# A fused transformer step on one core: gathers issued ahead of stores, half-array products in one run, nine weight loads in one run

### Which function is being tuned?

```python
h = _L0_tok_ref(x, L0_tok_W)                  # patches -> tokens
h = jnp.concatenate([h, txt], axis=1)
h = h + _L0_attn_ref(_layernorm(h), ...)      # 12 heads, rope, causal, a sink column
h = h + _L0_ffn_ref(_layernorm(h), ...)       # 16 experts, top 2 of them for each token
h = h + _L1_attn_ref(_layernorm(h), ...)
h = h + _L1_ffn_ref(_layernorm(h), ...)       # 8 experts, top 1

def _L0_ffn_ref(x, Wr, W1, b1, W2, b2):
    probs = softmax(einsum('bld,ed->ble', x, Wr))
    top_p, top_idx = jax.lax.top_k(probs, 2)
    # for each expert e, weighted by its gate:
    #   gelu(x @ W1[e] + b1[e]) @ W2[e] + b2[e]      192 -> 768 -> 192
    return x + y
```

### Which lines change?

There are five parts.
- POOL issues the gather of block j+3 ahead of the store of block j.
- `hidden_block` does all half-array products of a block first and then all full-array ones. The sums of a bank begin with the first half-array product of that bank.
- SP asks for the nine later second weights in one run, after the last `ln_rows` store and the attention's last `oT_ps`, ahead of the first weights of block 3.
- In the drain, `divide` of the last sample and the last two residuals move ahead of routing steps, and the last step of `locate` becomes a function of its own, `spread`, that comes later.
- PE's `keep_warm` calls of the drain have other numbers and places.

```diff
@@ SP
             sp.wait_ge(oT_ps, B)
+            for e in range(EARLY_W2, E0):
+                load_second(e)
             for j in range(NW1, NBLK):
...
-                if EARLY_W2 + j - NW1 < E0:
-                    load_second(EARLY_W2 + j - NW1)
@@ POOL
             for j in range(NBLK):
-                store(j)
                 if j + 3 < NBLK:
                     fetch(j + 3)
+                store(j)
@@ DVE, the end of attention(0)
                 residual(6)
+                divide(B - 1)
                 if l == 0:
                     locate(0)
-                divide(B - 1)
                 second_norm(6)
-                if l == 0:
-                    choose(1)
-                    name_picks(1)
                 residual(7)
                 residual(8)
                 if l == 0:
-                    locate(1)
+                    choose(1)
                 second_norm(7)
                 second_norm(8)
                 if l == 0:
+                    name_picks(1)
+                    locate(1)
+                    spread(0)
+                    spread(1)
                     choose(2)
                     name_picks(2)
                     locate(2)
+                    spread(2)
...
+            def spread(g):
+
+                lo, hi = BATCHES[g]
+                n, picks = hi - lo, slice(TOPK * lo, TOPK * hi)
                 tt(in_hot[:, picks, :], pos[:, picks].unsqueeze(2).to_broadcast([P, TOPK * n, S]),
                    iota[:, :].unsqueeze(1).to_broadcast([P, TOPK * n, S]), ALU.is_equal).then_inc(in_done, 1)
@@ PE, the end of attention(0)
                 if l == 0:
                     route0(range(4, 6))
-                    keep_warm(2, 7)
...
-                    keep_warm(4, 5, 128)
+                    keep_warm(2, 5, 128)
+                    route0(range(6, 7))
+                    keep_warm(13, 5, 128)
                     pe.wait_ge(pick_done, 2)
                     place_earlier(1, range(0, 4))
                     place(1)
-                    route0(range(6, 7))
-                    keep_warm(8, 5, 128)
...
-                    keep_warm(2, 2)
                     route0(range(7, NT))
                     place_earlier(2, range(4, 6))
-                    keep_warm(4, 2)
                     find_rows(0)
                     find_rows(1)
+                    keep_warm(2, 2)
                     place(2)
                     find_total()
-                    keep_warm(6, 2)
+                    keep_warm(5, 2)
                     find_rows(2)
@@ PE, hidden_block
                 for c in range(0, FC, 2):
-                    at = slice(c // 2 * S, c // 2 * S + S)
-                    for k in range(2):
-                        mm(bank[1 + 2 * p + k][:, at], w1a[w][:, (c + k) * P:(c + k + 1) * P], xs[p][:, 0, :], start=True,
-                           stop=False, skip_group_check=True)
                     for k in range(2):
                         low = slice(k * C1, (k + 1) * C1)
-                        ins = mm(bank[1 + 2 * p + k][:, at], w1b[w][low, c // 2 * P:(c // 2 + 1) * P], xs[p][low, 1, :],
-                                 start=False, stop=True, skip_group_check=True)
+                        mm(bank[1 + 2 * p + k][:, c // 2 * S:(c // 2 + 1) * S], w1b[w][low, c // 2 * P:(c // 2 + 1) * P],
+                           xs[p][low, 1, :], start=(c == 0), stop=False, skip_group_check=True)
+                for c in range(FC):
+                    ins = mm(bank[1 + 2 * p + c % 2][:, c // 2 * S:(c // 2 + 1) * S], w1a[w][:, c * P:(c + 1) * P], xs[p][:, 0, :],
+                             start=False, stop=True, skip_group_check=True)
                 ins.then_inc(hid_ps, 1)
```

### What does the profiler show before the change?

One profiled execution on the slowest core, in us unless ns is written; L12 is line 12 of the kernel. 1 busy time (PEld: TensorE's weight loads), 2 busy tenths in 40 slices (PEclk: granted clock), 3 DMA queues, 4 the chain that ended last, 5 costly groups with the idle time before them and its releaser, 6 DMA issues.

```text
span 807.8 us, 12346 instructions
## 1 busy us (share of the span) xinstructions
PE 605.4 (75%) x4855; PEld 449.1 (56%) x4863; DVE 161.9 (20%) x448; ACT 169.9 (21%) x529; POOL 149.7 (19%) x354
## 2 busy tenths in 40 slices
PE   8899999766647746756656764666556989999998
PEld 4577777455535635645544543555444746666556
DVE  3255546410100000000000000000000046664101
ACT  1344431121111111111111111111111224444140
POOL 2333331311221121121121111111111122221100
PEclk9999985875575565566665565555665799999599
DMA  7910010132232221121121121111210030000001
GB/s 212 349 74 3 2 28 22 30 130 70 81 130 70 86 92 45 43 72 48 54 63 47 41 64 59 42 41 42 70 50 15 16 83 2 3 2 2 0 1 42
DMA packets 25930, 47.00 MB, mean 58 GB/s; under 512 B 5817, under 2 KB 16263, under 8 KB 25746
## 3 DMA queue, kind: packets, MB, share of 16 engines
q1 hardware_dynamic: 22802, 38.87, 15.0%
q0 software_dynamic: 3072, 7.34, 3.2%
HBM read 41.11 MB, written 5.10 MB: 57 GB/s over the span
## 4 chain that ended last, share of the span: by engine, by line
PE 68%; DMA 12%; issue 7%; POOL 6%; DVE 4%; ACT 2%; DVEq 0%; POOLq 0%; SPq 0%; ACTq 0%
PE quad L1339 14%; DMA xg<-ln_rows,row_in 11%; PE bank L1312 10%; PE bank L1316 8%; PE bank L961 7%; PE quad L961 4%; POOL y_rows L454 4%; PE quad L1312 2%; PE bank L1145 2%; PE quad L1109 2%; PE quad L1134 2%; PE bank L1084 2%; PE bank L1300 2%; POOL tick L437 2%; PE bank L1152 1%
## 5 line engine op out<-in xcount | busy, mean ns | idle before, releaser
L1300 PE MATMUL bank<-ident,xg 128*128 128x128 f32 x32 | 14.9, 465 | 176.3 <-DMA xg<-ln_rows,row_in 176.3
L1339 PE MATMUL quad<-arena,hb 128*128 128x192 f32 (+1 forms) x384 | 115.8, 481 | 0.0
L1300 PEld LDWEIGHTS bank<-ident,xg 128*128 128x128 f32 x32 | 5.7, 179 | 188.1 <-DMA xg<-ln_rows,row_in 187.9
L1339 PEld LDWEIGHTS quad<-arena,hb 128*128 128x128 f32 x384 | 104.1, 297 | 6.4 <-issue 6.1
L916 DVE TENSOR_TENSOR ys<-quad,arena 128x192 f32<-128x192 f32 x32 | 11.4, 358 | 466.1 <-PE quad L1339 466.1
L1312 PE MATMUL bank<-xs,w1a 128*128 128x128 f32 x288 | 91.6, 455 | 1.5 <-issue 0.5
L437 POOL TENSOR_TENSOR tick<-tokn 1x1 f32<-1x1 f32 x64 | 14.6, 227 | 398.4 <-DVE ys L916 389.6
L1312 PEld LDWEIGHTS bank<-xs,w1a 128*128 128x128 f32 x288 | 68.1, 315 | 20.6 <-issue 20.0
L590 ACT ACTIVATE hb<-bank,w1a 128x128 f32<-128x128 f32 x144 | 44.5, 375 | 161.1 <-PE bank L1316 80.6
L1316 PE MATMUL bank<-xs,w1b 64*128 64x128 f32 x288 | 74.0, 487 | 0.0
L582 ACT COPY xs<-bank 128x256 f32<-128x256 f32 x32 | 12.0, 373 | 265.3 <-PE bank L1301 265.3
(11 more groups left out here) (231 smaller groups left out, 819.2 us busy)
## 6 DMA issues: line engine op xcount, KB each, us to landing
w1a<-in_w_dram SPq DMA_DIRECT2D x32, 387.0 KB
arena<-in_w_dram SPq DMA_DIRECT2D x16, 576.0 KB, 5.4
w1b<-in_w_dram SPq DMA_DIRECT2D x32, 192.0 KB
arena<-in_patchT_dram SPq DMA_DIRECT2D x6, 288.0 KB, 5.6
arena<-in_b_dram SPq DMA_DIRECT2D x1, 1536.0 KB, 9.4
arena<-y_rows SPq DMA_DIRECT2D x16, 96.0 KB, 2.0
out_dram<-h SPq DMA_DIRECT2D x8, 96.0 KB, 1.6
arena<-in_wtokT_dram SPq DMA_DIRECT2D x2, 288.0 KB, 4.3
```

The lines of the kernel that those rows point to most:

```text
L1300: nc.tensor.transpose(bank[0][:, 0:S], xg[j % 3][:, 0:P], ident[:, :])
L1339: ins = mm(bank[5 + p][:, 0:C], hb[p][:, c, :], w2, start=(c == 0), stop=(c == FC - 1))
```

### What were the times without the change?

| | |
|---|---|
| three runs | 806.18 us median, 800.66 to 808.04 |
| profiled execution | 809.62 us, span 807.8 us |
| PE busy, with a mean granted clock of 0.744 | 605.4 us, 75% of the span |
| PE weight loads (beside the products) | 449.1 us |
| DVE, ACT, POOL busy | 161.9, 169.9, 149.7 us |
| moved by DMA | 47.00 MB, 58 GB/s on average |

### What was expected?

The expert loop (483.4 of 807.8 us) was bound by PE waiting for gathers and working at a low clock; loop -300, second weights +1, drain -2 gave 505, a few low-clock turns 508 us; case range 490 to 540, overall 490 to 605.

### Did it help?

The kernel now needs 36.7% less time.

The changed kernel takes 510.3 us (508.6 to 512.5) against 807.1 us in the same session; the ratio is 0.633 with an interval of 0.628 to 0.638. The profiled execution has a span of 507.0 us, where the earlier trace rows come from one of 807.8. The forecast was 508.

A forecast was written before the change was run, and what follows sets the result against it.

The forecast's parts named there:

- The order on POOL hides the gather: Expert loop: gather issued ahead of the store; mean turn (P + G)/2, PE's turn P, down product to landing G, if P < G.
- under 35, in about half of the turns: Sign to look for: PE's wait for gathers in the expert loop falls from 176 us to under 35.
- The clock: Expert loop, largest and least certain term: high clock for nearly all of it, from 0.63 to over 0.9.
- the run of full-array products: Expert loop: hidden and down product in one full-array run, some 6.3 us at the low clock, were to raise the clock.
- low-clock rivals: Expert loop: clock hovers, half the turns low, 571 us, 15%; or clock stays low, 636 us, 11%.
- The loop's sum: Expert loop at the high clock: 6.3, fifteen turns 79.5, sixteen 92.8, then 2.1 and 2.5; 183 us against 483.3.
- the rival that I gave 8%: Expert loop: gathers land in 3.9 instead of 2.9 us beside the weights, adding 0.5 us a turn, 523 us; 8%.
- my 4.9: Expert loop: PE's own turn at the high clock, 4.9 us, and 5.3 in the second half.
- The 0.43 us that I added to every turn of the second half: Blocks 16 to 31: another 0.43 us between transpose and product, where PE reads the expert's number.
- The changes of mode: Hidden products: four fewer full/half-array changes a block, 0.19 us each, save 0.75 us at the high clock, 1.05 at the low.
- The second weights and the drain: Before the loop: nine weights in one run delay the first gather, +1 us; the drain's new order, -2 us.
- my upper bound, +4: Drain: +4 us if the clock stays low there and the thirteen dummy products end after rstd.

The follow-up runs named there:

- e9_dummies26: Kernel before the change, with 26 products of zeros put in PE's wait for the gather in 26 of 32 turns: 714.7 us against 809.2.
- e1_gather_only: Kernel before the change, with only POOL's order changed, fetch(j + 3) ahead of store(j): 526.9 us against 803.1.
- e2_run_only: Kernel before the change, with only the hidden products reordered, all half-array ones first, then all full-array ones: 731.5 us against 803.1.

### Why was the prediction right, point by point?

**The order on POOL hides the gather**: right. Two lines gave 276 us, and a turn that waits alternates with turns that don't, or wait less. 22 waits of 23.9 us in 31 turns against "under 35, in about half of the turns": the sum was right, the waits were more and shorter.

**The clock** was the term on which the sum hung, and its mechanism held: standstill lost it (e9_dummies26), its absence kept it (e1_gather_only). My reason for the high clock was half wrong. I put weight on the run of full-array products; the clock stayed at 0.97 without it. That run does raise the clock in a loop that still waits (e2_run_only), a gain that I had priced nowhere in the forecast, as it vanishes once the wait is gone. The low-clock rivals did not come about.

**The loop's sum**, 183 us, measured 184.8. Its terms were less exact than their sum. From the third first transpose (171.57) to the seventeenth (251.77) a turn was 5.73 us where I had 5.3: the gathers' landing went from 2.9 to 3.6 us, the rival that I gave 8%, and one turn had the 3.89 us wait behind DVE's write. From there to the last (338.86) it was 5.81 where I had 5.8. Against the slower landing, PE's own turn at the high clock was shorter than my 4.9: 4.8, and 4.57 where nothing holds it up. The 0.43 us that I added to every turn of the second half for reading the expert's number are there only behind a wait (0.31 to 0.53 us); in a turn without one nothing is left of them, so it is a cost of standing still, not of the block.

**The changes of mode**: 0.19 us each expected, 0.20 measured; 12 to 24 us beside the waits, measured 15 in the median and 12 in the loop of the profiled execution.

**The second weights and the drain** were the steps that failed, small as they are. I took 1 us for the first gather under the run of weights; it was 3.6. The window of the changed kernel shows the traffic, 417 GB/s with DMA engines fully busy, where the row that I had used showed 272:

```profile
154.00:162.00 8.00, 7.50 (x44) 3.09 (x43) 4.87 (x19) 0.00 (x0) 2.79 (x5) 0.64 1.02 417
```

My estimate from the Trainium skill (DMA: Bandwidth & Descriptors, Queues, rings and completion order) was 3 us. The measured 3.6 is near that size; that whole packets of the weights stood ahead of the gather's is not shown by any run here. And for the drain I took -2 us; its end came 3.4 us later (row_in at 157.99, 154.57 before). The clock was 0.50 from 140 to 145, where it had been 1.00 before, and the thirteen dummies stood on the path at that clock:

```profile
146.43 3.73 PE quad L974 x13
```

That is nearly my upper bound, +4. Behind the loop, where I expected nothing, the profiled execution was 9.4 us shorter (156.5 against 165.9, at 1.00 against 0.94). The start, 7.1 us late where I had a gain of 1, and this end cancel: that 508 comes so close to 510 is in part luck.

### What carries over to other kernels?

With a ring of n buffers, look at where in the issuing queue the next load stands, not at n: a load behind a store that waits for the current result has lost one turn of lead, whatever the ring's size. Price such a turn as the larger of PE's turn and the mean of turn and latency, and add what the engine pays behind each wait (here 0.22 us in the transposes, and 0.3 to 0.5 us where PE reads an expert's number). A wait on TensorE may cost its clock as well: look at the granted clock behind each wait, and fill the wait or remove it before tuning the products.

### What did the runs show of the hardware?

- POOL's one-element instruction stood for 2.37 us while DVE wrote 2304 columns from two SBUF operands (2.55 us), and for 0.76 us beside writes of 0.95 us. It did so in the kernel before too (2.37 us at 205.56), and PE's wait for the gather behind it was 7.5 us, the longest of all. The Trainium skill (SBUF — State Buffer, SBUF: two separate sides) says that the two engines share a port pair, held for a whole instruction by the one that takes it; the trace agrees.
- Nine dummy products right behind real ones (2.1 us), with 4.3 us of standstill after them, did not keep the clock; twenty-six that filled 5.6 us to the next real product did (0.93 over the loop instead of 0.63).
- In executions of kernels whose code behind the loop is the same, what follows the loop took 156.5 to 167.1 us, at granted clocks of 1.00 to 0.93.
